# Two bias vectors laid out by the host once per partition, and loaded as 256 KB ranges, in a pre-norm transformer block on eight cores

## The edit

The host writes bv and bo as 128 x 512 arrays with 128 equal rows. The two loads read these arrays, 256 KB each, row p for partition p, instead of reading one row of 2 KB 128 times. The destinations, the place of the loads in the queue and all waits are as before.

```diff
--- before.py
+++ after.py
@@ -368,7 +368,7 @@
             load_qk(wk_sb, wk, wk_loaded, 0)
             load_qk(wq_sb, wq, wq_loaded, 0)
             load_v(0)
-            sp.dma_start(bv_sb[:], bv.partition_broadcast(P)).then_inc(bv_loaded, 16)
+            sp.dma_start(bv_sb[:], bv).then_inc(bv_loaded, 16)
             load_qk(wk_sb, wk, wk_loaded, 1)
             load_qk(wq_sb, wq, wq_loaded, 1)
             load_x(2)
@@ -381,7 +381,7 @@
                 load_raw(n)
             sp.wait_ge(xT_ps, NT)
             sp.dma_start(wo_sb[:], wo.rearrange("(c p) n -> p c n", p=P)).then_inc(wo_loaded, 16)
-            sp.dma_start(bo_sb[:], bo.partition_broadcast(P)).then_inc(bo_loaded, 16)
+            sp.dma_start(bo_sb[:], bo).then_inc(bo_loaded, 16)
             own = xk.rearrange("(t p two) d -> two p t d", p=P, two=SHARE)[SHARE - 1]
             sp.dma_start(xr[:], own).then_inc(xr_loaded, 16)
             for n in range(GU_RAW, len(RAW)):
@@ -924,11 +924,12 @@
 
     t = lambda w: np.ascontiguousarray(np.asarray(w).T)
     lay = lambda w, n: np.ascontiguousarray(w.reshape(NC, P, n, -1).transpose(2, 1, 0, 3))
+    rows = lambda b: np.ascontiguousarray(np.broadcast_to(np.asarray(b), (P, D)))
     x = np.asarray(L0_attn_x)
     shared = {
         "wk": lay(t(L0_attn_Wk), BLOCKS).reshape(BLOCKS, P, D), "wq": lay(t(L0_attn_Wq), BLOCKS).reshape(BLOCKS, P, D),
-        "wv": lay(t(L0_attn_Wv), HALVES), "bv": np.asarray(L0_attn_bv), "wo": t(L0_attn_Wo),
-        "bo": np.asarray(L0_attn_bo), "wg": t(L0_ffn_w_gate), "wu": t(L0_ffn_w_up), "wd": t(L0_ffn_w_down),
+        "wv": lay(t(L0_attn_Wv), HALVES), "bv": rows(L0_attn_bv), "wo": t(L0_attn_Wo),
+        "bo": rows(L0_attn_bo), "wg": t(L0_ffn_w_gate), "wu": t(L0_ffn_w_up), "wd": t(L0_ffn_w_down),
     }
     row = np.arange(P)
     cols = np.zeros((P, len(COL)), np.float32)
```

## The computation

```python
def _layernorm(x, axis=-1, eps=1e-05):
    m = jnp.mean(x, axis=axis, keepdims=True)
    v = jnp.var(x, axis=axis, keepdims=True)
    return (x - m) / jnp.sqrt(v + eps)
...
        B, L, D, H = (32, 64, 512, 32)
        HD = D // H
        b, l, d = x.shape
...
        q = (x @ Wq.T + bq).reshape(b, l, h, hd).transpose(0, 2, 1, 3)
        k = (x @ Wk.T + bk).reshape(b, l, h, hd).transpose(0, 2, 1, 3)
        v = (x @ Wv.T + bv).reshape(b, l, h, hd).transpose(0, 2, 1, 3)
        scores = jnp.einsum('bhqd,bhkd->bhqk', q, k) / math.sqrt(hd)
        causal = jnp.tril(jnp.ones((l, l), bool))
        scores = jnp.where(causal, scores, -jnp.inf)
        att = jax.nn.softmax(scores, axis=-1)
        out = jnp.einsum('bhqk,bhkd->bhqd', att, v)
        out = out.transpose(0, 2, 1, 3).reshape(b, l, d)
        return out @ Wo.T + bo
...
        def _bitlinear(x, w):
            scale = jnp.mean(jnp.abs(w))
            q = jnp.round(jnp.clip(w / (scale + EPS), -1.0, 1.0))
            deq = q * scale
            return x @ deq.T
        gate = _bitlinear(hidden_states, w_gate)
        up = _bitlinear(hidden_states, w_up)
        inter = gate * up
        out = _bitlinear(inter, w_down)
        return out
...
    x = x + _L0_attn_ref(_layernorm(x, axis=-1), L0_attn_Wq, L0_attn_bq, L0_attn_Wk, L0_attn_bk, L0_attn_Wv, L0_attn_bv, L0_attn_Wo, L0_attn_bo)
    x = x + _L0_ffn_ref(_layernorm(x, axis=-1), L0_ffn_w_gate, L0_ffn_w_up, L0_ffn_w_down)
    return x
```

## Baseline

| what | value |
|---|---|
| time before, median of 3 runs | 131.34 us (131.12 to 149.1) |
| time of the profiled execution | 130.98 us |
| its span on the slowest core | 128.8 us |
| spans of cores 0 to 7 | 128.8, 127.8, 128.7, 128.5, 128.8, 127.8, 127.8, 127.7 us |
| busy of the span: PE, VectorE, ScalarE, GpSimd | 94%, 62%, 60%, 43% |
| HBM read by one core | 14.76 MB |
| DMA queue q1, share of 16 engines' span | 40.0% |
| TensorE's wait for a DMA in the first 60 us, core 0 | 0.9 us, for Wk, before 13.4 us |
| the same, core 5 | 0.7 us, for Wq |
| the same, core 2 | none |

### Profiler output for the unedited kernel

How to read it: one execution, slowest core, us unless ns; L and a number is a source line. 1 busy time by engine, 2 the same in 40 slices (tenths; PEclk the granted TensorE clock), 3 DMA queues, 4 the chain that set the end, 5 groups by cost and what they waited for, 6 DMA issues and landing times.

```text
span 128.8 us, 3966 instructions; the slowest of 8 cores (127.7 to 128.8 us)
## 1 busy us (share of the span) xinstructions
PE 121.0 (94%) x1592; PEld 97.5 (76%) x1592; DVE 80.5 (62%) x265; ACT 77.8 (60%) x130; POOL 55.7 (43%) x107
## 2 busy tenths in 40 slices
PE   4989999999999999999699999999999999999991
PEld 4978879868688866767676975678896398999770
DVE  0720799455769999969772997999921474222022
ACT  4031242799499968889786897782696124663200
POOL 7410120070059437594109948791174560732320
PEclk9999999999999999999999999999999999999999
DMA  3898999999999899700000000000000000000004
GB/s 92 180 291 274 354 245 283 294 315 333 315 379 194 144 267 372 269 4 5 0 5 8 3 0 5 0 5 0 5 0 5 0 5 0 0 5 0 0 5 163
DMA packets 6321, 15.53 MB, mean 121 GB/s; under 512 B 704, under 2 KB 960, under 8 KB 6304
## 3 DMA queue, kind: packets, MB, share of 16 engines
q1 hardware_dynamic: 6304, 15.28, 40.0%
HBM read 14.76 MB, written 0.52 MB: 119 GB/s over the span
## 4 chain that ended last, share of the span: by engine, by line
PE 64%; DMA 11%; DVE 10%; SPq 6%; ACT 4%; issue 2%; DVEq 0%
PE ps L889 13%; DMA wg_sb<-in_wg 11%; PE ps L800 9%; PE ps L815 8%; PE ps L788 7%; PE ps L903 7%; PE ps L833 7%; PE ps L868 6%; PE ps L850 4%; DVE ps L610 3%; SPq L360 3%; PE ps L778 3%; ACT probs L515 2%; SPq L352 2%; DVE den L639 1%
## 5 line engine op out<-in xcount | busy, mean ns | idle before, releaser
L610 DVE CUSTOM_DVE_ANT_0 ps<-ps,future 128x256 f32<-128x256 f32 (+1 forms) x64 | 33.6, 592 | 8.4 <-PE ps L815 8.0
L515 ACT ACTIVATE probs<-ps 128x896 f32<-128x896 f32 (+1 forms) x24 | 20.0, 882 | 4.1 <-PE ps L833 4.1
L800 PE MATMUL ps<-wv_sb,xT 128*128 128x256 f32 x64 | 17.8, 388 | 0.1
L788 PE MATMUL ps<-xT,wk_sb 128*128 128x256 f32 x64 | 17.8, 386 | 0.0
L833 PEld LDWEIGHTS ps<-q_sb,k_sb 32*128 32x128 f32 x384 | 12.1, 186 | 4.8 <-ACT probs L515 2.1
L833 PE MATMUL ps<-q_sb,k_sb 32*128 32x128 f32 (+1 forms) x384 | 13.4, 275 | 1.8 <-ACT probs L515 1.4
L478 POOL TENSOR_TENSOR il<-inter,ih 128x256 f16<-128x256 f32 (+1 forms) x12 | 7.5, 631 | 16.5 <-ACT ih L560 16.4
L815 PE MATMUL ps<-k_sb,q_sb 32*128 32x256 f32 (+1 forms) x128 | 13.7, 518 | 0.8 <-ACT k_sb L503 0.4
L503 ACT ACTIVATE k_sb<-ps,columns 128x256 f32<-128x256 f32 x16 | 8.1, 559 | 8.9 <-PE ps L788 8.8
L800 PEld LDWEIGHTS ps<-wv_sb,xT 128*128 128x128 f32 x64 | 11.0, 190 | 2.6 <-issue 1.3
L555 ACT ACTIVATE gate_s<-ps 128x256 f32<-128x256 f32 (+1 forms) x12 | 4.4, 364 | 14.1 <-PE ps L889 14.1
(11 more groups left out here) (84 smaller groups left out, 259.1 us busy)
## 6 DMA issues: line engine op xcount, KB each, us to landing
wg_sb<-in_wg SPq DMA_DIRECT2D x4, 688.0 KB, 16.2
wu_sb<-in_wu SPq DMA_DIRECT2D x4, 688.0 KB, 21.6
wd_sb<-in_wd SPq DMA_DIRECT2D x5, 512.0 KB, 16.8
xa<-in_xk SPq DMA_DIRECT2D x4, 256.0 KB, 6.2
wk_sb<-in_wk SPq DMA_DIRECT2D x4, 256.0 KB, 9.1
wq_sb<-in_wq SPq DMA_DIRECT2D x4, 256.0 KB, 9.3
wv_sb<-in_wv SPq DMA_DIRECT2D x2, 512.0 KB, 8.3
wo_sb<-in_wo SPq DMA_DIRECT2D x1, 1024.0 KB, 22.2
```

The costliest lines, as they stand in the source:

```text
L515: act.activation(probs[qt][t % PROBS[qt]][:, 2 * n:2 * n + 2, 0:cols], pair, ACT.Exp, scale=HD ** -0.5).then_inc(exp_done[qt], 1)
L610: dve.tensor_tensor_reduce(out=part, in0=part, in1=future[:, lo:L], scale=1.0, scalar=NEG, op0=ALU.add, op1=ALU.max, accum_out=mx[blk % 2] ...
L788: i = mm(place(("k", half, n), 0, LQ), wk_sb[:, n, P * c:P * c + P], xT[:, c, LQ * half:LQ * half + LQ], start=(c == 0), stop=(c == NC - 1))
L800: i = mm(place(("v", late, n), 0, HF), xT[:, c, P * at:P * at + P], wv_sb[:, half, c, :], start=(c == 0), stop=(c == NC - 1))
```

## Measured

Run time went down by 0.58%.

The changed kernel took 130.49 us in the median (130.25 us at the least) against 131.32 us for the kernel before: a ratio of 0.9942, with a 95% interval of 0.992 to 0.9963. The 0.8 us are small and clear of noise.

The account below looks back on a forecast made before the run. The prediction took TensorE, busy for 94% of the span, as the bound, with the change acting only through loads. From 131.34 us it took some 0.2 us, a share of core 0's 0.90 us wait: 131.1 us, range 130.2 to 131.9 us.

Parts of the forecast that it names:

- the slowest core hardly moves: Core 2, without TensorE DMA waits in its first 60 us, spans 128.7 us against core 0's 128.8; some 0.2 us gained.
- The second wait, on core 0: TensorE's wait for the Wk block issued 0.47 us behind bv: at most 0.90 us comes back, only on core 0.
- does not stand out: Old bv load: landed 7.4 us after issue, against a median 9.8 us for equal-size Wk blocks read from distinct rows.
- bo does not matter: GpSimd adds bo at 46.5 to 49.1 us, VectorE takes the sum at 80.1; 31 us slack hides any gain.
- The rival: Distinct rows cost more memory bandwidth with eight cores loading; second Wk block about 1.5 us later, giving 132.8 us.

## Afterwards

### Why the prediction was right, and which step of it missed

The prediction was 131.1 us with a range of 130.2 to 131.9 us, from 131.34 us; the changed kernel took 130.49 us against 131.32 us, a ratio of 0.9942 (0.992 to 0.9963). The direction and the range held, but the gain was 0.8 us where 0.2 us was forecast, and the route that gave it on two of the three slowest cores was not in the prediction. That the number still fell into the range is owed to the width of the range.

The main cause: before, 128 reads of bv's one row made a later load late, and ScalarE's fixed order handed that on to TensorE. The first 688 KB chunk of the gate weights landed 3.31 us behind the last Wq block, and 2.15 us behind it after the change. ScalarE has a pass over that chunk ahead of a key block's evacuation, so the keys came late, and TensorE, dense from there on, ended late by what it had waited and a little more. With only bv's load changed, the chunk was early (2.13 us) and no core waited for Wk or for keys; with only bo's load changed, it was late (3.57 us), four cores waited, and an execution took 131.21 us. Over all executions of that round, the cores at full clock (a mean granted clock of 0.98 or more) spanned 127.89 us on the mean with bv alone changed (longest 128.4 us), 128.49 us with bo alone changed (129.7 us) and 128.56 us before (131.5 us). With the same arrays declared in the same order, the chunk was late on every core when the one row was read 128 times (3.72 us, and the time that of the kernel before: ratio 0.9996, 0.995 to 1.0043) and early when the 128 rows were read (2.38 us). With the chunk alone delayed in the changed kernel, by swapping two issues, all eight cores waited 1.3 to 2.3 us for keys and one execution took 133.78 us, a part of it from a lower granted clock on two cores.

Step by step:

- The step that missed: "the slowest core hardly moves", with 0.2 us as the term for it in the sum; the median fell by 0.8 us. Core 2 had no TensorE wait for a DMA and still spanned 128.7 us, which was taken as proof that the loads did not set its end. Its TensorE waited 0.36 us for ScalarE, at 25.82 us, and ScalarE had waited 3.10 us for the gate chunk at 23.15 us. A load can hold TensorE through another engine, and then no row says "DMA" on TensorE. The chain of waits named it: 13.52 us of "DMA wg_sb<-in_wg" on that core.
- The second wait, on core 0: 0.90 us for the second Wk block. It was rightly named, and it went: the block is taken at 12.10 us and not at 13.40 us, and the rest of core 0 is 1.4 us earlier. The prediction gave it 0.90 us as the most that could come back; core 0 needed 119.60 us from its first query matmul on before and 118.45 us after, 1.15 us less. That this wait came from the repeated row is less firmly shown than the late chunk: core 0's bv itself was not late (0.95 us behind its forerunner), and waits for a Wk block stood on 6 of 32 cores in the four kernels that read the small bv row from its old place, and on 2 of 40 cores in the five that read distinct rows of bv.
- The read "does not stand out", by 7.4 us from issue to landing against 9.8 us for Wk blocks: such a time holds the wait behind the loads ahead, which is longer for the three Wk blocks issued behind bv, so it could not show the cost of a read. The conclusion was true of the load itself in the trace of before: bv landed 0.98 us behind its forerunner, and 1.04 us with distinct rows. False as a verdict on the access: its cost appeared 8 us later, at another load. With the same row in another place it stood at the load itself: 3.00 us with row 0 of a large array, on the mean, and a best time of 132.36 us.
- bo does not matter: right. Its load is 0.7 us quicker, with no use on the path, as GpSimd's sum had a slack of 31 us. The last load lands 2.0 us earlier (50.05 and not 52.09 us), but this too hangs in part on bv: with bv alone changed it landed at 51.05 us, with bo alone changed at 52.02 us.
- The rival, that distinct rows cost more bandwidth: it did not occur. The same 15.28 MB took 37.4% of the 16 engines' span on core 0, against 38.1% on the same core before.

How much of the 0.8 us is accounted for: from its first query matmul to its end, every core of the changed kernel takes 118.4 to 118.6 us; before, cores 0, 2 and 4 took 119.6, 119.0 and 119.0 us. With 118.5 us on every core, the slowest core of the profiled execution before would have spanned 128.4 us (core 3: 9.85 us to its first query matmul, and 118.5 us) and not 128.8 us. That is some 0.4 us of the 0.8 us. The rest lies in executions that were not profiled, and their spans bear it out. In four executions the slowest core of the changed kernel spanned 128.3 to 128.5 us. With bv alone changed no core at full clock spanned more than 128.4 us, while the kernel before, on the same chip, had 16 of 32 such cores over 128.5 us and one, with a granted clock of 0.984, at 131.5 us. In nine executions of the kernel before with all eight cores at full clock, on another chip, the slowest core spanned 129.2 to 130.9 us, and not 128.8 us as in its profiled one. The profiled execution of before was thus a mild one. The waits differ from one execution to the next: the kernel with the small row read from its old place, whose time was that of the kernel before, had up to 2.4 us above 118.5 us on a core. How the second 0.4 us divides among waits is not shown, as the executions that were not profiled have no rows.

Why the cost of the repeated row falls on a load 8 us later when the row is a small array in its old place, and on the load itself when it lies elsewhere, stays open. The traces show that it is one stretch of slow transfer: between 18 and 20 us a core moved 180 GB/s on the mean of eight cores before and 307 GB/s after. The Trainium skill, in "DMA: Bandwidth & Descriptors", section "Latency and other measured facts", tells that copies with rows at large power-of-two distances in HBM lose up to half their rate, and calls the aliasing of channels as the reason an inference. Here the rows of neighbouring partitions lie at most 5,504 bytes apart, so these runs do not test it. What these runs show is that the cost goes with the place of the array in the order of declaration (bv 1.85 us on the mean with its 2 KB array declared last, 0.98 us in the old place); that channels are the reason, no run here shows.

### What to carry to other kernels

A row that one load reads once for each partition is worth laying out in full by the host if other loads are under way and something ahead of the dense stretch waits for them: here it gave 0.6% with bv. Off that stretch, with bo, it changed the end by nothing that could be measured. To tell whether loads hold an engine, follow the chain of waits through the engines in between: a fixed order on ScalarE turned a late chunk into a wait that TensorE's rows put down to ScalarE. And compare each load's landing with that of its forerunner in both traces, since a load can pay for another one. Where the slowest of eight cores sets the time, a single profiled execution can be a mild one; the spans of all cores in all executions tell more.

### What the runs showed of the hardware

- Reading one 2 KB row 128 times costs 0 to 2.4 us at the load itself, for 256 KB, depending on which array it is in, on the order of declaration and on the core: it landed 0.6 to 3.4 us behind its forerunner, and distinct rows 0.7 to 1.3 us. With the two small arrays declared last, bv landed 2.85 to 3.37 us behind its forerunner on cores 0, 2, 5 and 7 and 0.64 to 0.72 us on cores 1, 3, 4 and 6. The DMA issues of cores 4 and 5 of that kernel:

```profile
bv_sb<-in_zbv SPq DMA_DIRECT2D x1, 256.0 KB, 6.0
```

```profile
bv_sb<-in_zbv SPq DMA_DIRECT2D x1, 256.0 KB, 9.5
```

- The cost can fall on another load: with the small row in its old place, a 688 KB chunk that landed some 11 us behind it came 3.72 us behind its own forerunner, and 2.38 us with the same arrays declared and distinct rows read.
- For bv, in the kernel with the two small arrays declared last, it was one core of each neighbouring pair (0 and 1, 2 and 3, 4 and 5, 6 and 7) that was slow. For bo it was again one of each pair in two kernels: slow at 1.9 to 2.5 us on cores 0, 2, 5 and 7, and 0.6 to 0.7 us on the others, in the kernel with ScalarE's order changed; slow at 2.0 to 2.4 us on cores 1, 2, 5 and 7, and 0.6 to 0.7 us on the others, in the kernel whose small arrays were read from their old place. It is no rule: bo was slow on all eight cores with bv alone changed (2.2 to 3.0 us) and with the small arrays declared last (1.6 to 3.0 us). The Trainium skill, in "HBM Reference", section "Specifications (TRN2)", says that the two cores of a pair share the bandwidth of one memory. That a repeated row slowed just one of the two in these kernels is not explained by a shared bandwidth, and no run here shows its cause. With row 0 of the large arrays all eight cores were slow (2.3 to 3.4 us).
- Read as distinct rows, bo landed 0.6 to 0.7 us behind its forerunner on every core of the changed kernel.
- TensorE's granted clock could fall after a wait: in the changed kernel with its first two gate chunks issued in swapped order, core 3 stood 2.3 us for keys ahead of 27.7 us, and its granted clock was 0.83 from 26 to 30 us and 0.75 from 30 to 34 us. Core 7 stood 1.7 us and had 0.58 from 26 to 30 us, while core 4 stood 1.8 us and kept 1.00.
